# One core, five graph layers in fp32: the first dense stage and the projection as one block, the dense weights split while the tables are built

## The chip, the cores and the metric

The kernel runs on one core of a Trainium2 chip. A core has TensorE (PE in the profile), VectorE (DVE), ScalarE (ACT), GpSimd (POOL) and SyncE (SP, which here only issues transfers), each with its own queue of instructions that it takes in order. The metric is the time of one execution on the device, in microseconds. Lower is better.

## The reference, cut to what matters

1250 nodes with 1024 features, 21250 edges. The first two layers are the ones that the change touches:

```python
# layer 0: a dense matrix W, given as 21250 entries (row, col, weight) that are summed
W = zeros((1024, 1024)).at[src, dst].add(edge_weight)
x = layernorm(x + (x @ W.T + bias))

# layer 1, attention over the graph; its beginning is the projection
ms = mean(square(x), axis=-1, keepdims=True)
h  = (x * rsqrt(ms + 1e-6) * rms_w) @ W_down        # 1024 -> 256
xl = h @ Wl                                          # 256 -> 256, four heads of 64
xr = h @ Wr
# then per edge: score = att . leaky_relu(xl[src] + xr[dst]), softmax by dst, weighted sum of xl[src]
```

Behind these come the output product of layer 1 and three more dense layers that sum over the neighbours of each node. Every matrix product is done in three passes of fp32r operands: a number is split into a high part (the rounded value) and a low part (the rest), and high x high, high x low and low x high are added in PSUM.

## The kernel before, in words

Nodes are tiles of 128 rows, ten tiles (`BLOCKS`), 1280 rows with the padding. A program has five stages, each an instruction block with a barrier at its end.

1. Tables (`setup`, `build_graph`). The edges are sorted into 116 cells of 11 nodes, four cells to a batch, 29 batches. For each batch VectorE compares edge keys and sources with a row of numbers (L383, two comparisons, the one-hot tiles `build_key_hot` and `build_src_hot`), ScalarE multiplies the source one-hot tile by the edge weights (L436, eight instructions) and copies counts out of PSUM (L444), TensorE multiplies one-hot tiles (L475 counts, L484 weights) and transposes the counts (L497), and VectorE adds both to what is held (L398 weights, L392 counts). The weights are needed for the first 24 batches. SP stores each batch of weights to DRAM as `wt_d`, the transposed dense matrix (L347), and each finished tile of counts as `counts_d` (L354).
2. First dense stage (`dense_stage`, name `first`). SP loads x twice, once to be transposed and once to be added (`added`), and the 1024x1024 matrix from `wt_d` in eight blocks of 128 rows; ScalarE makes the high part of each (L658) and VectorE the low part (L665). For each tile TensorE transposes x (L757), ScalarE and VectorE split it (L775, L798), TensorE multiplies (L681), VectorE adds bias and x (L811, L816) and norms the rows (L704 to L710, with one root on ScalarE, L699), and SP stores the tile in `x1_d`. PSUM holds two tiles of transposed x and two of the result.
3. Projection (`project_stage`). SP loads the tiles of `x1_d` again, and W_down, Wl and Wr in blocks, and at the end of that queue one row of attention weights (`att_row`). For each tile: transposes (L917), split (L955, L992), sum of squares and root (L957, L959), 24 matmuls of 256 columns to `down_ps` (L681), scaling by the root (L999, L1002), two transposes (L928), split (L964, L1007), 12 matmuls to `xl_ps` and `xr_ps`, and out of PSUM with the score of the node with itself (L972 to L1024). SP stores all of it, and when eight tiles are stored it loads the own scores for the attention stage (L890, L894).
4. Attention (`attention_stage`), 5. the remaining layers (`layers_stage`). They are the same in both kernels.

No scheduler moves instructions: on each engine they stand in the order in which the code issues them, and waits on semaphores do the rest. In the dense stage transposes run one tile ahead (`skewed`), in the projection too (`unrolled`).

## Time and profile before

| | |
|---|---|
| Time, median of 3 runs | 1755.47 us (1753.26 to 1757.83) |
| Profiled execution | 1757.6 us, its span 1755.8 us |
| PE busy | 1551.4 us, 88% of the span |
| PEld (weight loads, beside PE) | 1334.5 us, 76% |
| DVE busy | 853.1 us, 49% |
| ACT busy | 455.8 us, 26% |
| POOL busy | 317.8 us, 18% |
| Mean granted clock of TensorE | 0.951 |
| Moved by DMA | 202.59 MB, 115 GB/s on average |

A line of the view by stretch gives, after the stretch, its length, the busy time of each engine with the number of its instructions, the granted clock of TensorE as a share of 2.4 GHz, the mean busy share of the 16 DMA engines and the bytes moved per second. A line of the timeline gives start, length, engine, line of the code, operation and tiles (out<-in), and in brackets how long the engine had stood idle before and which engine ended that. A line of the view by tile gives for one instruction the shortest, median and longest duration in ns.

### The profile page before, as it was taken

How to read it: one execution, taken by the hardware profiler on the slowest of the kernel's cores; microseconds unless marked ns; L12 is line 12 of the kernel's file. 1: busy time of each engine (PE TensorE's matmuls, PEld its weight loads, DVE VectorE, ACT ScalarE, POOL GpSimd, SP SyncE). 2: the span in 40 equal slices, each digit the busy share in tenths (PEclk: the TensorE clock that was granted, in tenths of full speed). 3: DMA queues.
4: the chain of work that ended last, by engine and by line, in shares of the span. 5: the costliest groups of instructions: out<-in, count | busy, mean ns of one | idle time of the engine just before them, and what ended most of it. 6: DMA issues, size and time to landing. Idle time of an engine off the chain costs nothing.

```text
span 1755.8 us, 21824 instructions
## 1 busy us (share of the span) xinstructions
PE 1551.4 (88%) x8455; PEld 1334.5 (76%) x8455; DVE 853.1 (49%) x1264; ACT 455.8 (26%) x788; POOL 317.8 (18%) x321
## 2 busy tenths in 40 slices
PE   0787998485999999976599998999999999999995
PEld 0786786474999999964488887888888888888884
DVE  6785555454688888857613335333111143233332
ACT  3673210342333333314411113113000131121110
POOL 3000000002766666505500000001000010000000
PEclk9996899697899999987899999999999999999998
DMA  0244532415444444407512223424222252232231
GB/s 11 77 117 135 187 142 79 175 55 143 129 124 135 139 124 136 120 24 273 189 54 102 89 82 118 144 99 148 103 90 78 79 198 102 93 132 102 102 115 71
DMA packets 100476, 202.59 MB, mean 115 GB/s; under 512 B 24774, under 2 KB 58846, under 8 KB 100378
## 3 DMA queue, kind: packets, MB, share of 16 engines
q1 hardware_dynamic: 77274, 126.43, 21.5%
q0 software_dynamic: 23104, 74.83, 12.4%
q8 instruction: 65, 1.06, 0.2%
q14 instruction: 33, 0.27, 0.0%
HBM read 147.29 MB, written 53.92 MB: 115 GB/s over the span
## 4 chain that ended last, share of the span: by engine, by line
PE 48%; DVE 2%; DMA 1%; ACT 1%; DVEq 1%; issue 1%; POOL 0%; SPq 0%; ACTq 0%
PE layers_y_ps L1685 30%; PE layers_sum_ps L1648 16%; PE layers_turn_ps L1667 2%; DVE layers_y L710 1%; DMA layers_raw<-in_L_gnn_W_self 1%; DVEq L1838 1%; ACT layers_w_hi L1733 1%; DMA layers_counts<-mixed_d 0%; ACT layers_plain L1759 0%; DVE layers_w_lo L1800 0%; DMA layers_counts<-counts_d 0%; DVE layers_ln_stats L704 0%; DVEq L705 0%; DVE layers_y L1837 0%; DVE layers_turned_lo L1808 0%
## 5 line engine op out<-in xcount | busy, mean ns | idle before, releaser
L1140 POOL DMA_INDIRECT attention_got<-xl_d,attention_src x200 | 214.9, 1074 | 484.6 <-DMA attention_src<-in_src_held 381.2
L1685 PE MATMUL layers_y_ps<-layers_w_hi,layers_turned_hi 128*128 128x512 f32 x840 | 268.4, 401 | 10.6 <-DVE layers_turned_lo L1808 10.6
L1808 DVE TENSOR_TENSOR layers_turned_lo<-layers_turn_ps,layers_turned_hi 128x1024 fp32r<-128x1024 f32 (+1 forms) x60 | 65.3, 1088 | 427.5 <-ACT layers_turned_hi L1743 427.5
L1685 PE MATMUL layers_y_ps<-layers_w_hi,layers_turned_lo 128*128 128x512 f32 x840 | 262.7, 394 | 0.0
L1685 PE MATMUL layers_y_ps<-layers_w_lo,layers_turned_hi 128*128 128x512 f32 x840 | 262.6, 394 | 0.0
L1648 PE MATMUL layers_sum_ps<-layers_parts_hi,layers_counts 128*128 128x512 f32 x600 | 186.7, 393 | 8.5 <-POOL layers_parts_lo L1595 5.3
L1685 PEld LDWEIGHTS layers_y_ps<-layers_w_hi,layers_turned_hi 128*128 128x128 f32 x840 | 155.9, 192 | 41.1 <-DVE layers_turned_lo L1808 12.3
L1648 PE MATMUL layers_sum_ps<-layers_parts_lo,layers_counts 128*128 128x512 f32 x600 | 186.4, 392 | 0.0
L1685 PEld LDWEIGHTS layers_y_ps<-layers_w_hi,layers_turned_lo 128*128 128x128 f32 x840 | 160.2, 191 | 34.1
L1685 PEld LDWEIGHTS layers_y_ps<-layers_w_lo,layers_turned_hi 128*128 128x128 f32 x840 | 159.9, 190 | 34.3
L1648 PEld LDWEIGHTS layers_sum_ps<-layers_parts_hi,layers_counts 128*128 128x128 f32 x600 | 113.7, 190 | 32.8 <-issue 5.7
L1743 ACT ACTIVATE layers_turned_hi<-layers_turn_ps 128x1024 fp32r<-128x1024 f32 (+1 forms) x60 | 54.9, 916 | 301.4 <-PE layers_turn_ps L1667 301.4
L1648 PEld LDWEIGHTS layers_sum_ps<-layers_parts_lo,layers_counts 128*128 128x128 f32 x600 | 113.7, 190 | 23.9
L1843 DVE TENSOR_TENSOR layers_y<-layers_y_ps,layers_side 128x1024 f32<-128x1024 f32 x50 | 61.2, 1224 | 128.3 <-PE layers_y_ps L1685 126.2
L1182 PEld LDWEIGHTS attention_score_ps<-edges_att_pick,attention_bent 128*128 128x128 f32 x800 | 106.9, 194 | 4.5
L1215 PE MATMUL attention_mix_ps<-attention_weighted,attention_hot 128*126 128x260 f32 x400 | 103.8, 401 | 5.2 <-DVE attention_weighted L1359 2.4
L1182 PE MATMUL attention_score_ps<-edges_att_pick,attention_bent 128*128 128x4 f32 x800 | 96.7, 244 | 0.0
L1263 ACT ACTIVATE attention_bent_r<-attention_bent 128x512 fp32r<-128x512 f32 x100 | 62.7, 627 | 116.0 <-DVE attention_bent L1313 87.2
L1313 DVE TENSOR_TENSOR attention_bent<-attention_message_ps,attention_scaled 128x512 f32<-128x512 f32 x100 | 68.4, 684 | 40.8 <-ACT attention_scaled L1255 40.6
L1215 PEld LDWEIGHTS attention_mix_ps<-attention_weighted,attention_hot 128*126 128x126 f32 x400 | 72.7, 193 | 18.8 <-DVE attention_weighted L1359 9.1
L1255 ACT ACTIVATE attention_scaled<-attention_message_ps 128x512 f32<-128x512 f32 x100 | 59.4, 594 | 80.9 <-PE attention_message_ps L1164 80.0
L1319 DVE TENSOR_REDUCE attention_pair_max<-attention_spread_ps 128x2 f32<-128x512 f32 x100 | 68.6, 686 | 17.9 <-PE attention_spread_ps L1188 16.4
(256 smaller groups left out, 2257.0 us busy)
## 6 DMA issues: line engine op xcount, KB each, us to landing
layers_counts<-counts_d SPq DMA_DIRECT2D x30, 640.0 KB, 3.8
attention_dst_wide<-in_dst_held SPq DMA_DIRECT2D x20, 640.0 KB, 4.7
layers_rest<-x_d SPq DMA_DIRECT2D x23, 512.0 KB, 3.5
self_d<-layers_y POOLq DMA_DIRECT2D x20, 512.0 KB, 2.9
layers_side<-self_d SPq DMA_DIRECT2D x20, 512.0 KB, 4.0
layers_x<-x_d SPq DMA_DIRECT2D x17, 512.0 KB, 4.1
layers_raw<-in_L_gnn_W_self POOLq DMA_DIRECT2D x16, 512.0 KB, 4.7
layers_raw<-in_L_gnn_W_neigh POOLq DMA_DIRECT2D x16, 512.0 KB, 4.9
```

Of the source, the lines that this page charges most:

```text
L1140: pool.indirect_dma_start(got[s][:, t, :], None, xl_d, bass.IndirectOffsetOnAxis(src[s][:, t:t + 1], 0))\
L1182: nc.tensor.matmul(score_ps[j % 2][:, 2 * q + u, :], bent[c][:, k * PAIR + u * P:k * PAIR + (u + 1) * P], g["att_pick"][:, k, :], start=(q ...
L1215: last = nc.tensor.matmul(mix_ps[j % 2][:, :, :].rearrange("p h d -> p (h d)"), hot[j % 2][:, t:t + 2, :].rearrange("p t n -> p (t n)"), w ...
L1255: nc.scalar.activation(scaled[b][:, :], message_ps[b][:, :, :].rearrange("p k e -> p (k e)"), ACT.Copy, scale=SLOPE).then_inc(scaled_ready, 1)
L1263: nc.scalar.activation(bent_r[c][:, :], bent[c][:, :], ACT.Copy).then_inc(bent_r_ready, 1)
L1313: nc.vector.tensor_tensor(bent[c][:, :], message_ps[b][:, :, :].rearrange("p k e -> p (k e)"), scaled[b][:, :], ALU.max).then_inc(bent_rea ...
L1319: nc.vector.tensor_reduce(pair_max[j % 2][:, q, :], spread_ps[i % 2][:, :, :], AX.X, ALU.max)\
L1648: last = nc.tensor.matmul(sum_ps[:, a:a + HALF], counts[:, k, :], part[:, k, a:a + HALF], start=(i == 0), stop=(i == len(order) - 1))
L1685: last = nc.tensor.matmul(y_ps[n % 2][:, a:a + HALF], rows_in[:, k, :], w[:, begin + k, a:a + HALF], start=(k == 0 and p == 0), stop=(k == ...
L1743: nc.scalar.activation(hi.rearrange("p b n -> p (b n)"), turn_ps[:, 0:width], ACT.Copy)\
L1808: nc.vector.tensor_tensor(lo.rearrange("p b n -> p (b n)"), turn_ps[:, 0:width], hi.rearrange("p b n -> p (b n)").bitcast(F32), ALU.subtract)\
L1843: nc.vector.tensor_tensor(out, product, side[:, :], ALU.add).then_inc(y_ps_free, 1)
```

## The change

The first dense stage and the projection become one block, `front_stage`. `dense_stage`, `project_stage`, `skewed`, `unrolled` and `Moves` go.

- The dense weights are loaded and split in the table stage. `w_hi` and `w_lo` live on the right side of SBUF from before the tables. SP loads block k from `wt_d` into `w_lo` when the batches that it needs are stored; two batches later ScalarE copies it to `w_hi`, and GpSimd subtracts in place.
- The host gives x a second time, turned by blocks (`x_t`), so x is not transposed on TensorE. The turned tile 0 is loaded in the table stage.
- The bias is added to x ahead of the product, and one add brings the product in.
- On TensorE tile T's dense product stands in two halves. Between them are the two transposes of the down product of tile T-2 and the eight transposes of the normed tile T-1; behind the second half are the 12 matmuls to xl and xr of tile T-2 and the 24 matmuls to `down_ps` of tile T-1. The normed tile comes from SBUF and not from DRAM.
- There is one tile `y_ps` in PSUM instead of two. `att_row` is loaded before the loop over the tiles. The first lot of own scores is for seven tiles instead of eight.
- In the table stage three small operations on the edge fields are gone or done in place.

```diff
@@ build_graph
+    weights_at = [-(-(k + 1) * P // (CELL * BATCH)) for k in range(KB)]
+    high_at = [min(at + 2, BATCHES - 2) for at in weights_at]
@@ gpsimd
+            for k in range(KB):
+                pool.wait_ge(high_made, k + 1)
+                nc.gpsimd.tensor_tensor(w_lo[:, k, :], w_lo[:, k, :].bitcast(F32), w_hi[:, k, :].bitcast(F32),
+                                        ALU.subtract).then_inc(low_made, 1)
@@ sync
+            def load_weights(k):
+                sp.dma_start(w_lo[:, k, :].bitcast(F32), wt_d[k * P:(k + 1) * P, 0:FEAT]).then_inc(raw_ready[k], 16)
+
+            sp.dma_start(xt_first[:, :, :].rearrange("p b n -> p (b n)"), rows(xt_d, 0))\
+                .then_inc(first_ready, 16)
             for b in range(BATCHES):
                 if b < WEIGHT_BATCHES:
                     sp.wait_ge(weight_out, b + 1)
+                if b in weights_at:
+                    sp.wait_ge(weight_stored, 16 * b)
+                if b < WEIGHT_BATCHES:
                     sp.dma_start(wt_d[...], g["weights_held"][...]).then_inc(weight_stored, 16)
+                if b in weights_at:
+                    load_weights(weights_at.index(b))
...
@@ scalar
+            def split_weights(k):
+                act.wait_ge(raw_ready[k], 16)
+                nc.scalar.activation(w_hi[:, k, :], w_lo[:, k, :].bitcast(F32), ACT.Copy).then_inc(high_made, 1)
+
             for b in range(BATCHES + 1):
                 if b < WEIGHT_BATCHES:
                     weigh_hot(b)
                 if b >= 1:
                     take_counts(b - 1)
+                for k in range(KB):
+                    if high_at[k] == b:
+                        split_weights(k)
@@ front_stage, tensor
+            for tile in range(BLOCKS + 2):
+                if tile < BLOCKS:
+                    multiply(tile, 0)
+                if tile >= 2:
+                    turn_down(tile - 2)
+                if 1 <= tile <= BLOCKS:
+                    turn(tile - 1)
+                if tile < BLOCKS:
+                    multiply(tile, 1)
+                if tile >= 2:
+                    multiply_down(tile - 2)
+                if 1 <= tile <= BLOCKS:
+                    multiply_turned(tile - 1)
@@ front_stage, scalar
+            split_x(0)
+            load_table(nc, g, ACT.Sqrt)
+            split_x(1)
+            for tile in range(BLOCKS + 2):
+                if tile >= 2:
+                    take_heads(tile - 2)
+                if tile < BLOCKS:
+                    norm.root(act, nc, g, tile + 1)
+                    square_sum(tile)
+                if tile == 0:
+                    act.wait_ge(s["rms_ready"], 16)
+                    for split in (w, left, right):
+                        split.high(act, nc)
+                if tile + 2 < BLOCKS:
+                    split_x(tile + 2)
+                if 1 <= tile <= BLOCKS:
+                    take_down(tile - 1)
+                if tile < BLOCKS:
+                    take_turned(tile)
@@ front_stage, vector
+            def finish(tile):
+                u = tile % 2
+                dve.wait_ge(s["bias_added"], tile + 1)
...
+                dve.wait_ge(s["multiplied"], tile + 1)
+                nc.vector.tensor_tensor(y[:, u, :], y_ps[:, :], x[:, u, :], ALU.add).then_inc(s["y_ps_free"], 1)
+                dve.drain()
+                norm.program(dve, nc, y[:, u, :], y[:, u, :], tile + 1).then_inc(s["normed"], 1)
...
+            for tile in range(BLOCKS + 2):
+                if tile < BLOCKS:
+                    finish(tile)
+                if tile >= 2:
+                    take_heads(tile - 2)
+                if 1 <= tile <= BLOCKS:
+                    scale_down(tile - 1)
+                if tile == 0:
+                    for split in (w, left, right):
+                        split.low(dve, nc)
+                    dve.wait_ge(s["att_ready"], 16)
+                    add_bias(1)
+                if tile + 2 < BLOCKS:
+                    split_x(tile + 2)
+                    add_bias(tile + 2)
+                if 1 <= tile <= BLOCKS:
+                    take_down(tile - 1)
+                if tile < BLOCKS:
+                    take_turned(tile)
```

The order on ScalarE in the middle of the table stage before; `build_src_weight` is the scaled one-hot tile of a batch, `build_counts` the counts of the batch ahead of it:

```order
L436 ACTIVATE build_src_weight<-build_src_hot,build_edge_weight 128x128 x8
L444 ACTIVATE build_counts<-build_count_ps 110x512
L436 ACTIVATE build_src_weight<-build_src_hot,build_edge_weight 128x128 x8
L444 ACTIVATE build_counts<-build_count_ps 110x512
L436 ACTIVATE build_src_weight<-build_src_hot,build_edge_weight 128x128 x8
```

The same place in the changed kernel, where `dense_w_lo` holds the raw block of weights:

```order
L450 ACTIVATE build_src_weight<-build_src_hot,build_edge_weight 128x128 x8
L458 ACTIVATE build_counts<-build_count_ps 110x512
L462 ACTIVATE dense_w_hi<-dense_w_lo 128x1024
L450 ACTIVATE build_src_weight<-build_src_hot,build_edge_weight 128x128 x8
L458 ACTIVATE build_counts<-build_count_ps 110x512
```

One copy of 128x1024 has come between two batches, and this at each third batch, eight times. On SP's queue the same stretch reads now:

```order
L360 DMA wt_d<-held_weights_held 110x4x128 x2
L369 DMA counts_d<-held_counts_t 1280x1x128
L360 DMA wt_d<-held_weights_held 110x4x128
L350 DMA dense_w_lo<-wt_d 128x1024
L360 DMA wt_d<-held_weights_held 110x4x128 x2
```

The load of a block stands behind the store of counts and the store of one more batch.

TensorE at the beginning of a tile of the projection before; `project_dt_ps` takes the transposed down product, `project_xt_ps` the transposed next tile:

```order
L928 MATMUL project_dt_ps<-all_ident,project_down 128x128 x2
L917 MATMUL project_xt_ps<-all_ident,project_x 128x128 x8
L681 MATMUL project_xl_ps<-project_left_hi,project_dt_hi 128x256
```

TensorE in the changed kernel, tile 2, up to the first matmul of the heads; `front_y_ps` is the dense product, `front_yt_ps` the transposed normed tile:

```order
L755 MATMUL front_y_ps<-dense_w_hi,front_xt_hi 128x512 x16
L755 MATMUL front_y_ps<-dense_w_lo,front_xt_hi 128x512 x8
L778 MATMUL front_dt_ps<-all_ident,front_down 128x128 x2
L765 MATMUL front_yt_ps<-all_ident,front_y 128x128 x8
L755 MATMUL front_y_ps<-dense_w_lo,front_xt_hi 128x512 x8
L755 MATMUL front_y_ps<-dense_w_hi,front_xt_lo 128x512 x16
L593 MATMUL front_xl_ps<-front_left_hi,front_dt_hi 128x256
```

Both transposes have moved into the middle of a dense product, and 24 matmuls of 512 columns now stand between them and the heads that need the split of what they turned.

## Rows read from the trace of the kernel before

**Rows 1.** Busy time by stretch: length, engines, granted clock, DMA share and GB/s

```profile
0.00:167.85 167.85, 106.38 (x845) 101.19 (x845) 123.86 (x197) 88.99 (x230) 14.82 (x13) 0.94 0.27 75
167.85:181.27 13.42, 3.94 (x16) 3.17 (x17) 2.53 (x3) 3.34 (x4) 0.00 (x0) 0.50 0.90 346
181.27:300.12 118.85, 118.43 (x544) 97.91 (x544) 63.35 (x79) 17.70 (x24) 0.00 (x0) 0.98 0.36 129
300.12:313.80 13.68, 0.00 (x0) 0.00 (x0) 8.03 (x9) 0.50 (x2) 0.00 (x0) 0.67 0.30 105
...
325.25:337.51 12.26, 0.01 (x2) 0.01 (x1) 1.30 (x4) 0.19 (x1) 0.00 (x0) 0.64 0.85 332
337.51:407.75 70.24, 57.72 (x428) 51.94 (x428) 38.50 (x82) 30.07 (x64) 0.00 (x0) 0.97 0.21 57
407.75:420.45 12.70, 0.22 (x2) 0.16 (x2) 2.02 (x5) 0.66 (x2) 0.00 (x0) 0.61 0.51 103
```

**Rows 2.** Waits from 300 to 430 us: who for whom, total, times, longest

```profile
DVE project_rms L999 <- DMA project_att_row<-in_L_gnn_att: 10.8, 1, 10.8
```

**Rows 3.** The chain that ended last, by time, from 1102.99 us

```profile
1102.99 0.87 PE layers_turn_ps L1667 x8
1103.87 10.90 PE layers_y_ps L1685 x48
```

**Rows 4.** Timeline of PE in the projection, two matmuls 17 apart

```profile
349.89 0.28 PE L681 MATMUL project_down_ps<-project_down_lo,project_xt_hi 128*128 128x256 f32 x1
...
351.89 0.28 PE L681 MATMUL project_down_ps<-project_down_hi,project_xt_hi 128*128 128x256 f32 x1
```

**Rows 5.** Timeline of DVE, last tile of the dense stage

```profile
300.23 1.23 DVE L811 TENSOR_TENSOR first_y<-first_y_ps,first_bias 128x1024 f32<-128x1024 f32 x1 [5.26 <-PE first_y_ps L681]
...
305.03 0.81 DVE L710 TENSOR_SCALAR first_y<-first_y,first_ln_mean_var,first_ln_rstd 128x1024 f32<-128x1024 f32 x1
```

**Rows 6.** Timeline of DVE, heads and scaling in the projection

```profile
342.90 0.42 DVE L1014 TENSOR_TENSOR project_xr_lo<-project_xr_ps,project_xr_hi 128x256 fp32r<-128x256 f32 x1 [0.62 <-ACT project_xr_hi L972]
...
345.08 0.15 DVE L999 RECIPROCAL project_rms<-project_rms 128x1 f32<-128x1 f32 x1
345.38 0.48 DVE L1002 TENSOR_SCALAR project_down<-project_down_ps,project_rms 128x256 f32<-128x256 f32 x1
```

**Rows 7.** Timeline of DVE and of ACT in the table stage

```profile
64.98 0.69 DVE L398 TENSOR_TENSOR held_weights_held<-build_weight_ps,held_weights_held 110x512 f32<-110x512 f32 x1 [0.82 <-PE build_weight_ps L484]
...
67.09 1.22 DVE L383 TENSOR_TENSOR build_src_hot<-edges_iota,build_edge_src 128x1024 fp32r<-128x1024 f32 x1
...
72.88 0.69 DVE L398 TENSOR_TENSOR held_weights_held<-build_weight_ps,held_weights_held 110x512 f32<-110x512 f32 x1 [0.81 <-PE build_weight_ps L484]
...
74.01 1.06 DVE L383 TENSOR_TENSOR build_key_hot<-edges_iota,build_edge_key 128x880 fp32r<-128x880 f32 x1
...
70.70 0.57 ACT L444 ACTIVATE build_counts<-build_count_ps 110x512 f32<-110x512 f32 x1
72.10 2.45 ACT L436 ACTIVATE build_src_weight<-build_src_hot,build_edge_weight 128x128 f32<-128x128 f32 x8 [0.83 <-DVE build_src_hot L383]
```

**Rows 8.** SP's queue at the fifth batch; all count stores: us to landing

```profile
66.22 0.64 SPq L354 DMA_DIRECT2D counts_d<-held_counts_t  x1
66.90 0.72 SPq L347 DMA_DIRECT2D wt_d<-held_weights_held  x1
...
counts_d<-held_counts_t SPq DMA_DIRECT2D x10, 640.0 KB, 4.6
```

**Rows 9.** The raw weight blocks of the dense stage, by tile

```profile
L658 ACT ACTIVATE first_w_hi<-first_w_raw x8: 1056/1058/1063, 178.8 to 191.0; 128x1024 fp32r<-128x1024 f32 x8
...
DMA to landing us min/median/max: 3.4/7.2/10.6
```

**Rows 10.** POOL's timeline, and DVE's L1800 from 863 to 870 us

```profile
863.82 2.40 POOL L1595 TENSOR_TENSOR layers_parts_lo<-layers_plain,layers_parts_hi 128x1024 fp32r<-128x1024 f32 x1 [2.90 <-ACT layers_parts_hi L1762]
...
L1800 DVE TENSOR_TENSOR layers_w_lo<-layers_raw,layers_w_hi x2: 1226/1900/2574, 864.7 to 867.4; 128x1024 fp32r<-128x1024 f32 x2
```

523 lines of the change are left out of this document (212 added, 311 removed).

## The prediction

> **What bounds the kernel now.** I read the granted clock and busy time by stretch first [rows 1]. They cut the part that the change touches into four pieces. Up to 167.85 us the tables are built. Up to 181.27 us, 13.42 us, TensorE waits for the dense weights: it has 3.94 us of transposes, while the DMA engines are 90% busy. Up to 300.12 us it multiplies without a gap, 118.43 of 118.85 us. Then come 13.68 us without one matmul, in which the last tile is normed, stored and loaded again. The projection starts at 313.80 us, stands still for 12.26 us in front of 337.51, and runs to 407.75 us with PE busy for 57.72 of 70.24 us. A last 12.70 us ends in the attention stage. So from 167.85 to 420.45 us there are 252.60 us, and the reader should see three holes in TensorE's work and one stretch in which it is filled to 82%.
>
> The view of waits names the second hole: VectorE waited 10.8 us for a row of attention weights [rows 2], a load that stands on SP's queue behind eight tiles of x, and everything after it on VectorE waits too. The rest of the kernel, after 420.45 us, runs the same instructions in both kernels, and its stages begin with a barrier, so what is gained in front of it is kept and I leave it at zero.
>
> **The front, part by part.** The new block is priced by TensorE's row of work, tile by tile, and each wait by VectorE's.
>
> Prices. 48 matmuls of 512 columns take 10.90 us and 8 transposes 0.87 us [rows 3]. A matmul of 256 columns costs (351.89 - 349.89) / 17 = 0.118 us from start to start [rows 4]. The norm ran from 300.23 to 305.84 us, 5.61 us [rows 5]; one of its two adds of 1.23 us goes (the bias is added to x beforehand), which leaves 4.3 us. VectorE's part of the two heads takes 345.08 - 342.90 = 2.2 us and scaling the down product 345.86 - 345.08 = 0.8 us [rows 6].
>
> 1. Start. The weights are already split and the turned x of tile 0 is loaded in the table stage, so TensorE waits for one ScalarE copy of 1.06 us [rows 9]: 1.1 us instead of 13.42 us. The copy for the low half (a pass that comes third) and the loads of bias and x lie beside tile 0, as does a 128x1024 add.
> 2. Tile 0: 10.90 us, and 2.0 us more for the clock. In the stretch before the dense stage it was 0.50, that is 1.2 GHz, and the projection, which begins after a hole, has 0.97 over 70.24 us, some 2.1 us lost [rows 1]. Sum 12.9 us.
> 3. There is one y_ps now instead of two, so tile 1 waits for VectorE's add of 1.23 us [rows 5] and two semaphores: 1.5 us. From tile 2 on 24 matmuls or more of the projection stand in between, and this costs nothing.
> 4. Tile 1 with its transposes: 11.8 us. Then TensorE wants the split of y(0). VectorE stands at 4.3 us (norm) after tile 0's product, ScalarE squares and roots for some 1.6 us, twelve small splits of 0.42 us follow, 5.0 us, and then four operations of 1.23 us: 4.3 + 1.6 + 0.4 + 5.0 + 4.9 = 16.2 us, where TensorE is at 1.5 + 11.8 = 13.3 us. A wait of 3 us, estimate 3.3 (between 0 and 6). Then 24 x 0.118 = 2.8 us.
> 5. Tiles 2 to 9: 10.90 + 0.87 + 0.25 for two transposes + 36 x 0.118 = 16.3 us each, 130.2 us. What could make it wait is the two transposes in the middle of tile T, which need the scaled down product of T-2. VectorE gives it 4.3 (norm) + 0.3 + 2.2 (heads) + 0.8 + 0.3 for semaphores = 7.9 us after the product of T-1. TensorE comes for it 36 x 0.118 = 4.2 us and half a product, 5.5 us, later: 9.7 us. It holds with 1.8 us to spare. In all VectorE has about 12 us of work in 16.3 and ScalarE about 5.
> 6. Tail. After the last product, M, nothing covers the chains: two transposes and eight after scaling at M + 8.1, to M + 9.3; high and low part of y(9), 2.4 us; 24 matmuls, 2.8 us at 2.4 GHz and 5.7 us at 1.2; scaling 0.8; transposes and splits 1.3; 12 matmuls 1.4 to 2.8; then heads, stores, loads of the own scores and the barrier, 12.7 us as before [rows 1], perhaps 1 less, since SP is no longer late with the first lot of own scores. M + 28 to M + 34, I take 30, of which 4.2 us is already in point 5: 25.8 us.
>
> Sum: 1.1 + 12.9 + 1.5 + 11.8 + 3.3 + 2.8 + 130.2 + 25.8 = 189.4 us against 252.60: 63.2 us less. The bounds are 184 us (no wait in point 4, a short tail) and 197 us (both long). What goes is 12.3 us at the start, 13.7 between the stages, 12.3 for the attention row, 8.7 us of transposes of x, 12.5 us of PE's gaps inside the projection, and some matmuls at half clock; what is late next is the tail.
>
> **The table stage pays for it.** It gains eight loads of 512 KB on SP's queue, eight copies on ScalarE and eight subtractions on GpSimd, and its loop has little room. In two batches (one even, one odd) VectorE adds weights at 64.98 us, adds counts, compares until 68.31 us, and 4.57 us later, at 72.88 us, the product comes back from ScalarE and TensorE [rows 7]. This loop takes 7.90 us and is never waited for by anything shorter: what delays ScalarE's scaling or VectorE's compare delays all batches of the same parity. ScalarE is free at 71.27 us and scales again at 72.10 us, so 0.83 us of room for a copy of 1.06 us [rows 7, 9].
>
> When does the raw block land? SP issues counts at 66.22 us and weights at 66.90 us [rows 8], and the load would go third, at 67.6 us. The counts land 4.6 us after issue, at 70.8 us [rows 8]; behind them are 732 KB, at 346 GB/s [rows 1] 2.1 us: 72.9 us. ScalarE, in order, waits 1.6 us, copies, is free at 74.0 us, and scales 1.9 us late. GpSimd subtracts from 74.0 to 76.4 us: its operation took 2.40 us at 863.82 us. VectorE's compares begin at 74.01 us. Beside that GpSimd operation a VectorE subtraction of the same kind (two inputs in SBUF) took 2574 ns instead of 1226 [rows 10], it waited for GpSimd's end, and the compares read two tensors in SBUF as well. That makes them 1.4 to 2.4 us late. Both delays fall in the same two batches, so the larger counts: 2.1 us a block. The eighth copy comes when no scaling is left (24 of the 29 batches have one), and the seventh half so: 6.5 x 2.1 = 13.6 us. Bounds: data early and no blocking 0.3 us a block, 2 us in all; waiting and a whole GpSimd operation one after the other 3.5 us x 7 = 24.5 us. I take 13.6 us, the value by the nearest rows. The tail of the table stage (degrees, no splitting) hides the rest; three small operations that go and one drain that comes at 42 us cancel.
>
> The Trainium skill, "SBUF — State Buffer", section "Who interferes with whom", says that a VectorE instruction with two SBUF inputs contends with a GpSimd instruction that reads SBUF, and that the one that issues first blocks the other for its whole length. The row of 2574 ns agrees; that the compares are blocked too no row here shows. By that rule a block costs nothing when VectorE's compare happens to be first and a whole GpSimd operation when it isn't, which would put the table stage anywhere from 3 to 17 us.
>
> **Sum.** 63.2 - 13.6 = 49.6 us. The profiled execution took 1757.6 us (span 1755.8), so 1708.0; the median of the runs shown is 1755.47, 2.1 less, so 1705.9. I say 1706 us.
>
> **Rivals.**
> A. The table stage hardly feels it: the raw blocks land before 71.3 us or the compares are not blocked, 4 us in all. For: the copy nearly fits ScalarE's 0.83 us of room, and who blocks whom is a matter of phase. Against: counts of 640 KB go ahead of each load. 1757.6 - 63.2 + 4 - 2.1 = 1696 us.
> B. TensorE waits in each tile of the front. For: the scaled down product is only 1.8 us early, by a chain over three engines in which each semaphore counts. If it is 3.8 us longer, each of eight tiles waits 2 us: 1706 + 16 = 1722 us. Against: every link is from a row, and VectorE is idle a quarter of the time.
> C. Slower: the loads in the table stage land as late as the worst one of the present weights, 10.6 us after issue [rows 9], at 78.2 us instead of 71.27. ScalarE then holds the loop for 6.9 + 1.06 - 0.83 = 7.2 us a block, and 2.4 us of GpSimd follow: 9.6 us x 7 = 67 us, more than the 63.2 saved: 1757.6 + 4 - 2.1 = 1759 us. It decides from 9.0 us a block on. Against: those loads queued behind 2 MB of others, here 860 KB are ahead.
> D. The change does not do what it says: x_t, split weights and the lag of one and two tiles are in the order of instructions, so only a barrier or a wait that I missed could undo it, and then the time is B's or worse.
>
> **How the numbers follow.** My forecast with a table stage 8 to 20 us longer: 0.57, its own range 1698 to 1714. A 0.22, B and D 0.15, C 0.03, better than A (a shorter tail with it) 0.03. The range goes from the best front with a table stage near A's, 1757.6 - 68.6 + 3 - 2.1 = 1690, to the worst front with the dearest table stage, 1757.6 - 55.6 + 24.5 - 2.1 = 1724. A measurement here tells 0.3%, some 5 us, from no change: faster by more than that 0.95, within it 0.01, slower 0.04.
>
> **What the new profile would show.** Right: the table stage ends at 178 to 184 us; the first dense matmul comes 1.1 us behind; the dense products follow each other at 16.3 us from tile 2 on with no idle of TensorE before the transposes in the middle; one hole of about 1.5 us after tile 0 and one of 3 us in tile 1; 30 us from the last product to the attention stage. In the table stage, compares of over 2 us beside GpSimd's subtractions, and ScalarE waiting for the raw weights. Wrong: a table stage that ends before 172 us (A) or after 195 us (C), a cadence of over 17 us (B), a mean clock in the front under 0.95, or an attention stage whose length changes by more than 3 us.

## The result, and the profile after

The changed kernel takes 1726.33 us (median of 8 runs, 1722.88 to 1731.48) against 1755.24 us for the kernel before on the same chip (8 runs, 1751.34 to 1762.08). The ratio is 0.9835, 95% interval 0.9816 to 0.9855. It is faster, by 29 us, where 49.6 us were forecast, and 2.3 us above the upper end of the range.

The profiled execution has a span of 1730.6 us, 25.2 us less than before. Three marks divide it: the load of ScalarE's root table in the tail of the table stage, the first instruction of ScalarE in the dense stage, and the table load that begins the attention stage. Timeline of ACT, the changed kernel:

```profile
195.71 1.28 ACT L473 ACT_TABLE_LOAD   x1
202.93 1.06 ACT L810 ACTIVATE front_xt_hi<-dense_xt_first 128x1024 fp32r<-128x1024 f32 x1 [1.21 <-PEq L94]
...
394.17 1.28 ACT L292 ACT_TABLE_LOAD   x1 [9.43 <-PEq L94]
```

And of the kernel before:

```profile
160.65 1.28 ACT L452 ACT_TABLE_LOAD   x1
...
167.85 0.20 ACT L292 ACTIVATE all_table_loaded<-all_one 128x1 f32<-128x1 f32 x1 [1.15 <-PEq L94]
...
420.45 1.28 ACT L292 ACT_TABLE_LOAD   x1 [11.91 <-PEq L94]
```

- Table stage: 195.71 - 160.65 = 35.1 us longer. The forecast said 13.6, its upper bound 24.5.
- Front: 394.17 - 202.93 = 191.2 us instead of 252.60, 61.4 us less. The forecast said 63.2.
- From the attention stage on: 1336.4 instead of 1335.4 us.

35.1 - 61.4 + 1.0 = -25.3, the difference of the spans but for rounding. The profiled execution took 1732.35 us, 6 us more than the median; by the medians, 28.9 us apart, the table stage would be some 31 us longer (61.4 - 1.0 - 28.9 = 31.5, an estimate). So the front came as forecast and the table stage did not, and the experiments are about the table stage. The same stretches by busy time, of the changed kernel (columns as in [rows 1]):

```profile
45.00:150.00 105.00, 82.10 (x565) 79.85 (x566) 69.50 (x75) 62.68 (x184) 13.76 (x5) 0.82 0.34 96
150.00:202.93 52.93, 42.70 (x269) 40.98 (x267) 36.15 (x40) 19.71 (x47) 7.71 (x3) 0.69 0.40 118
202.93:394.17 191.24, 171.46 (x940) 146.63 (x940) 110.22 (x184) 52.20 (x104) 0.00 (x0) 0.96 0.38 120
```

and of the kernel before:

```profile
45.00:150.00 105.00, 87.98 (x760) 85.15 (x761) 85.99 (x102) 71.39 (x218) 0.00 (x0) 0.99 0.36 98
```

In the same 105 us TensorE did 565 matmuls instead of 760, and its granted clock was 0.82 instead of 0.99. No term of the forecast has that clock. The waits of the changed kernel from 30 to 205 us (who for whom, total, times, longest):

```profile
DVE held_weights_held L414 <- PE build_weight_ps L505: 43.9, 18, 5.1
ACT build_src_weight L450 <- DVE build_src_hot L399: 40.9, 18, 4.0
ACT dense_w_hi L462 <- DMA dense_w_lo<-wt_d: 22.0, 8, 4.0
...
PE build_weight_ps L505 <- ACT build_src_weight L450: 19.0, 12, 3.6
```

The third line is the new wait, ScalarE for the raw block, 2.75 us each time on average. Around the first block ScalarE reads:

```profile
67.28 2.45 ACT L450 ACTIVATE build_src_weight<-build_src_hot,build_edge_weight 128x128 f32<-128x128 f32 x8 [0.31 <-DVE build_src_hot L399]
69.63 0.57 ACT L458 ACTIVATE build_counts<-build_count_ps 110x512 f32<-110x512 f32 x1
72.68 1.06 ACT L462 ACTIVATE dense_w_hi<-dense_w_lo 128x1024 fp32r<-128x1024 f32 x1 [2.48 <-DMA dense_w_lo<-wt_d]
73.65 2.43 ACT L450 ACTIVATE build_src_weight<-build_src_hot,build_edge_weight 128x128 f32<-128x128 f32 x8
```

and TensorE behind it:

```profile
66.54 3.34 PE L505 MATMUL build_weight_ps<-build_src_weight,build_key_hot 128*110 128x128 f32 x16 [1.50 <-ACT build_src_weight L450]
...
73.41 0.99 PE L496 MATMUL build_count_ps<-build_src_hot,build_key_hot 128*110 128x128 f32 x8
76.14 2.73 PE L505 MATMUL build_weight_ps<-build_src_weight,build_key_hot 128*110 128x128 f32 x16 [1.74 <-ACT build_src_weight L450]
...
81.41 1.73 PE L496 MATMUL build_count_ps<-build_src_hot,build_key_hot 128*110 128x128 f32 x8
82.94 3.70 PE L505 MATMUL build_weight_ps<-build_src_weight,build_key_hot 128*110 128x128 f32 x16
...
110.76 3.19 PE L505 MATMUL build_weight_ps<-build_src_weight,build_key_hot 128*110 128x128 f32 x16 [3.51 <-ACT build_src_weight L450]
```

ScalarE's waiting widens a hole in TensorE's row. Behind the first late copy it is little, 1.74 us where the hole at 66.54 us, before any late copy, was already 1.50; behind the third, at 110.76 us, it is 3.51. The clock falls to the lower of its two levels, 1.2 GHz: the next count matmuls take 1.73 us instead of 0.99 and the sixteen weight matmuls 3.70 instead of 2.00. It falls once, for part of the sixteen at 66.54 us (3.34 us), ahead of all late copies. VectorE waits for the weight matmuls (43.9 us in all), its compares are late, and ScalarE and TensorE wait for those. VectorE at the same place, with GpSimd's first subtraction from 73.83 to 76.18 us:

```profile
74.40 2.71 DVE L399 TENSOR_TENSOR build_key_hot<-edges_iota,build_edge_key 128x880 fp32r<-128x880 f32 x1
```

The compare of 1.06 us takes 2.71 us, as forecast. Who begins first decides: at 108.28 and 124.14 us a compare began 0.2 us ahead of GpSimd's subtraction, kept its 1.22 us, and the subtraction took 3.26 and 3.22 us instead of 2.35. In sum over the stage the compares are 11.5 us longer than before.

### The profile page after: what moved, and what is told of

It reads as the page before. It is cut to its first block, busy times and chain, and to the rows that moved or that the text cites. A ratio compares the mean times of both kernels' runs of the same rounds, so it can differ in the third digit from the quotient of the medians.

```text
span 1730.6 us, 21543 instructions
## 1 busy us (share of the span) xinstructions
PE 1556.0 (90%) x8375; PEld 1342.1 (78%) x8375; DVE 852.4 (49%) x1256; ACT 455.1 (26%) x786; POOL 337.5 (20%) x329
## 4 chain that ended last, share of the span: by engine, by line
PE 49%; DVE 2%; ACT 1%; DMA 1%; DVEq 1%; issue 1%; POOL 0%; POOLq 0%; ACTq 0%
PE layers_y_ps L1614 30%; PE layers_sum_ps L1577 16%; PE layers_turn_ps L1596 2%; DVE layers_y L622 1%; DMA layers_raw<-in_L_gnn_W_self 1%; ACT layers_w_hi L1662 1%; DVEq L1767 1%; DVE layers_w_lo L1729 0%; ACT layers_plain L1688 0%; DMA layers_raw<-in_L_gnn_W_up 0%; DVE layers_turned_lo L1737 0%; DVE layers_ln_stats L616 0%; DVEq L617 0%; ACT layers_ln_rstd L611 0%; DVE layers_y L1772 0%
## 5 line engine op out<-in xcount | busy, mean ns | idle before, releaser
L1614 PE MATMUL layers_y_ps<-layers_w_hi,layers_turned_hi 128*128 128x512 f32 x840 | 268.4, 401 | 12.9 <-DVE layers_turned_lo L1737 11.4
L1614 PEld LDWEIGHTS layers_y_ps<-layers_w_hi,layers_turned_hi 128*128 128x128 f32 x840 | 155.6, 191 | 43.9 <-DVE layers_turned_lo L1737 13.4
L1144 PEld LDWEIGHTS attention_mix_ps<-attention_weighted,attention_hot 128*126 128x126 f32 x400 | 72.7, 193 | 18.8 <-DVE attention_weighted L1288 9.2
L505 PE MATMUL build_weight_ps<-build_src_weight,build_key_hot 128*110 128x128 f32 x384 | 64.2, 337 | 19.2 <-ACT build_src_weight L450 19.0
```

The lines of the kernel that those rows point to most:

```text
L505: last = nc.tensor.matmul(weight_ps[s][:, c * P:(c + 1) * P], key_hot[s][:, 2 * c + t, :].bitcast(F32), src_weight[s][:, 2 * c + t, :], st ...
L1144: last = nc.tensor.matmul(mix_ps[j % 2][:, :, :].rearrange("p h d -> p (h d)"), hot[j % 2][:, t:t + 2, :].rearrange("p t n -> p (t n)"), w ...
L1614: last = nc.tensor.matmul(y_ps[n % 2][:, a:a + HALF], rows_in[:, k, :], w[:, begin + k, a:a + HALF], start=(k == 0 and p == 0), stop=(k == ...
```

## The experiments

Two suspects were on the table, and a third to exclude: ScalarE held by the late raw block, together with the fall of the clock; GpSimd's subtraction blocking VectorE's compares; and the eight loads themselves, on SP's queue and in DMA. In what follows the end of the table stage is told by the start of ScalarE's root table load, 160.65 us before and 195.71 us in the changed kernel.

**Copies later, by one line.** The split of block k two batches later:

```diff
-    high_at = [min(at + 2, BATCHES - 2) for at in weights_at]
+    high_at = [min(at + 4, BATCHES - 1) for at in weights_at]
```

> The changed kernel with one number changed: ScalarE copies a block of dense weights four batches after it could be loaded instead of two (the last one after batch 28). The raw block has then long landed. Theory W (ScalarE held for the late block is what costs in the table stage, with TensorE's clock falling in the hole): the waits of ScalarE for the raw block, 2.3 to 4.0 us each in the changed kernel, go, and the table stage ends at about 180 instead of 202.7 us, time about 1704. Theory L (GpSimd's eight subtractions, which block VectorE's comparisons, are the cost): the stage keeps most of its length, 195 us or more, time 1719 or more.

Measured: 1698.25 us (1696.16 to 1700.52), ratio 0.966 (0.963 to 0.969). Table load and attention stage in its timeline of ACT:

```profile
163.47 1.28 ACT L473 ACT_TABLE_LOAD   x1
...
361.33 1.28 ACT L292 ACT_TABLE_LOAD   x1 [9.50 <-PEq L94]
```

ScalarE waits for no raw block any more, the clock from 45 to 150 us is 1.00, and the table stage is 32.2 us shorter than in the changed kernel, more than the 23 us that theory W gave it. The front keeps its 190.6 us. The same instructions, with eight of them moved, give 28 us by the medians.

**No subtraction.** As the changed kernel, GpSimd's eight subtractions left out.

```diff
-            for k in range(KB):
-                pool.wait_ge(high_made, k + 1)
-                nc.gpsimd.tensor_tensor(w_lo[:, k, :], w_lo[:, k, :].bitcast(F32), w_hi[:, k, :].bitcast(F32), ...
```

> The changed kernel without GpSimd's eight subtractions (the low parts of the dense weights stay the raw weights; this part of the computation is left out). Theory L: VectorE's comparisons are all 1.07 and 1.22 us again, and the table stage ends near 180 us, time about 1704. Theory W: only the 13 us by which the comparisons are longer in sum at most go, less where ScalarE is late anyway: table stage at 192 to 200 us, time 1716 to 1724.

Measured: 1720.18 us (1718.97 to 1722.3), ratio 0.9791 (0.9761 to 0.982). Its table load:

```profile
188.90 1.28 ACT L469 ACT_TABLE_LOAD   x1
```

The compares are back at 1.06 and 1.22 us, the clock from 45 to 150 us is 0.85, and ScalarE waits 24.7 us for the raw blocks. The lock is real and worth 6 us by the medians. As the main cause it is refuted.

**Splits behind the loop.** Loads where the change puts them, all copies from batch 24 on, six low parts on VectorE at the end and two on GpSimd.

```diff
+    high_at = [24, 24, 25, 25, 26, 26, 28, 28]
...
+            low_weights(range(3))
             for b in range(BATCHES - TURN_LAG, BATCHES):
                 add_counts(b)
+            low_weights(range(3, 6))
```

> The loads stay in the table loop; ScalarE's copies come when no batch is left to scale (batches 24 to 28, two at a time), six subtractions are VectorE's behind its last comparison and between its last additions, two GpSimd's. If splitting inside the loop is the whole cost (W and L together) and the loads alone cost nothing, the table stage ends at 168 to 170 us, as before the change, and the time is 1726 - 34 = 1692. If the loads themselves (rival Q: queue and DMA traffic) carry a part, the loop is longer by that part before batch 24: 5 us of it would give 1697.

Measured: 1700.34 us (1699.48 to 1702.05), ratio 0.9676 (0.9648 to 0.9705); table load at 160.23 us, clock 1.00 from 45 to 150 us. The loads in the loop cost nothing that can be seen. It is 8 us above the 1692 us that I expected, and what it loses, against the first experiment too, is at the end, where the two engines lock each other. Its timeline of DVE:

```profile
156.60 7.70 DVE L425 TENSOR_TENSOR dense_w_lo<-dense_w_lo,dense_w_hi 128x1024 fp32r<-128x1024 f32 x3
...
165.27 3.48 DVE L425 TENSOR_TENSOR dense_w_lo<-dense_w_lo,dense_w_hi 128x1024 fp32r<-128x1024 f32 x3
```

and its timeline of POOL:

```profile
156.43 5.66 POOL L344 TENSOR_TENSOR dense_w_lo<-dense_w_lo,dense_w_hi 128x1024 fp32r<-128x1024 f32 x2 [114.42 <-ACT dense_w_hi L470]
```

VectorE's three subtractions take 7.70 us beside GpSimd's two and 3.48 us alone.

**Weights split in the front.** No load, copy or subtraction of them in the table stage; the new block begins with them, and tile 0 is multiplied block by block as they arrive.

```diff
+            for k in range(KB):
+                sp.dma_start(w_lo[:, k, :].bitcast(F32), wt_d[k * P:(k + 1) * P, 0:FEAT]).then_inc(dense_raw[k], 16)
...
+                if tile == 0:
+                    passes = [(part, k) for k in range(KB) for part in range(3)]
```

> Neither loads nor splits of dense weights in the table stage: they stand at the beginning of the front block, as in the kernel before, with tile 0 multiplied block by block as they come. The front block is otherwise the changed one. The table stage should end at 167 to 168 us; tile 0's product ends 26.7 us after it instead of 16, so the front takes 191.8 + 11 = 203 us: 1726 - 35 + 11 = 1702. This measures the front alone: 252.6 us before, 203 expected. If the table stage stays long without any of the three, neither W nor L nor Q is right.

Measured: 1703.28 us (1701.02 to 1709.79), ratio 0.97 (0.9664 to 0.9737). Table load at 160.73 us; the front then takes 368.69 - 167.93 = 200.8 us, 9.6 more than with weights that are ready. So the whole idea of moving the split into the table stage is worth 7 us with the subtractions between the compares (1696.25 us, below) and minus 23 us where the change puts it (1726.33).

**Is it the clock?** Copies two batches behind the load cost 28 us, ScalarE's late raw blocks being the start of it. How much is the wait itself, how much the clock that falls in the hole? The waits must stay and the clock must not fall. A first try: as the changed kernel, with eight more 128x128 matmuls on TensorE in each of the 24 batches with weights, just before it waits for the scaled tiles.

```diff
+                    for c in range(8):
+                        nc.tensor.matmul(filler_ps[:, 0:P], g["ident_r"][:, :], g["ident_r"][:, :],
+                                         start=True, stop=True)
                     pe.wait_ge(weighted_ready, b + 1)
```

> The changed kernel, but in each of the first 24 batches TensorE does eight more 128x128 matmuls (into a PSUM tile that nobody reads) before it waits for the scaled one-hot tiles. If a lower clock of TensorE is what makes each late raw block dear (the 16 weight matmuls take 3.7 us instead of 2.0 us), the extra work fills the hole, the clock in 45 to 150 us rises from 0.82 to over 0.92, the weight matmuls fall from a mean of 337 to under 300 ns, and the table stage ends near 192 us instead of 202.8: about 1716 us. If only the waiting of ScalarE counts, the extra matmuls (0.5 to 1.0 us a batch) gain nothing and add up to 10 us: 1726 to 1736 us. ScalarE still waits 2.2 to 3 us for each raw block under both.

Measured: 1723.01 us (1716.79 to 1727.01), ratio 0.9807 (0.9775 to 0.9839), clock 0.95. Its profiled execution lies 15 us below that of the changed kernel, its median 3 us, and its interval overlaps that of the changed kernel: inconclusive. A second try, with three matmuls of 128x512 in each place, and the changed kernel once more beside it:

```diff
+                    for _ in range(3):
+                        nc.tensor.matmul(filler_ps[:, :], g["ident_r"][:, :],
+                                         src_hot[s][:, 0:4, :].rearrange("p t n -> p (t n)"),
+                                         start=True, stop=True)
```

> The changed kernel, with three more matmuls of 128x512 in each of the 24 batches with weights, before TensorE waits for the scaled tiles (0.7 us a batch, about what its hole there is in the undisturbed loop). ScalarE still waits 2.2 to 4 us for each raw block. In the tail such matmuls kept the clock at 1.00. If the fallen clock is the larger part of the 28.5 us that early copies cost, the clock from 45 to 150 us is 0.97 or more, sixteen weight matmuls take 2.0 us throughout, the table load comes at 178 to 183 us instead of 195.7, and the time is 1708 to 1716 us. If ScalarE's waiting alone is the cost and the clock only a sign of it, the table load stays at 190 us or more and the time at 1722 to 1735 us.

> The changed kernel itself once more, beside it on the same chip, since its runs spread over 9 us: 1722 to 1731 us, clock from 45 to 150 us between 0.80 and 0.88, table load at 190 to 197 us.

Measured: 1723.97 us (1715.87 to 1727.41), ratio 0.9808 (0.9779 to 0.9838), for the first; 1725.74 us (1718.83 to 1728.79), ratio 0.9832 (0.9805 to 0.9859), for the changed kernel. The expected clock of 0.97 didn't come, it is 0.89. TensorE of the first shows why:

```profile
73.29 0.91 PE L502 MATMUL build_filler_ps<-build_src_hot,all_ident_r 128*128 128x512 f32 x3
77.22 3.75 PE L510 MATMUL build_weight_ps<-build_src_weight,build_key_hot 128*110 128x128 f32 x16 [3.02 <-ACT build_src_weight L451]
```

The hole behind the late copy is still 3.02 us long, and the clock falls in it. So this kernel doesn't separate the two causes either. The changed kernel's second profile does say one thing: its table load comes at 189.05 us, 6.7 us before that of the first profile and just before the expected 190, with the clock falling in fewer batches. The next kernel fills that hole and no more: 15 matmuls of 128x512 (3.4 us) in the batch whose scaling stands behind a late copy; and another does so without the three in the other batches.

```diff
-                    for _ in range(3):
+                    for _ in range(15 if b - 1 in high_at else 3):
```

> As the kernel with three 128x512 matmuls in each batch, but 15 of them (3.4 us) in the batch whose scaling stands behind a late copy, so that the hole that ScalarE's wait opens in TensorE's row is filled and ScalarE still waits. Clock from 45 to 150 us 0.97 or more. If the clock is a third to a half of the 25 to 28 us of early copies, the table load comes at 180 to 185 us and the time is 1711 to 1717 us. If the waits alone are the cost, 188 us or more and 1722 us or more. The fillers are 3 us in front of weights that wait anyway and should cost under 0.5 us each time.

> The same, without the three fillers in the other batches. If the holes behind late copies are what brings the clock down, 0.95 or more from 45 to 150 us and the same time as the kernel above within 3 us; if the ordinary holes of the loop suffice (in the changed kernel the first weight matmuls at the lower clock, 3.34 us at 66.54 us, stand before any late copy), the clock stays below 0.92 and the time above 1718 us.

Measured: 1713.58 us (1707.69 to 1715.49), ratio 0.9745 (0.9717 to 0.9772), and 1714.51 us (1711.36 to 1717.49), ratio 0.9753 (0.9728 to 0.9779). The first of the two by stretch:

```profile
45.00:150.00 105.00, 101.54 (x777) 93.68 (x776) 74.31 (x89) 68.08 (x201) 19.48 (x6) 1.00 0.41 114
```

Its wait (view of waits):

```profile
ACT dense_w_hi L463 <- DMA dense_w_lo<-wt_d: 23.2, 8, 3.8
```

And in its timeline of ACT:

```profile
179.44 1.28 ACT L474 ACT_TABLE_LOAD   x1
```

ScalarE waits 23.2 us for the raw blocks, as long as in the changed kernel. The clock is 1.00, and the kernel, with 39 us of fillers more on TensorE, is 12 us faster. One rival is left: the order of subtractions and compares has shifted too, and the compares are only 3.7 us longer than in the kernel before, where in the changed kernel it was 11.5 (8.2 in its second profile). The kernel with three fillers in every batch answers it. Its compares are 4.3 us longer and its ScalarE waits 23.7 us, both much as here, its clock is 0.89, and it takes 1723.97 us. With wait and lock alike, the clock from 0.89 to 1.00 is worth 10 us. The clock is therefore a cause and no mere sign. Its fall costs 12 us by the medians (1713.58 against 1725.74 to 1726.33), 15 us by the ratios, which compare each kernel with the kernel before on its own chip. A part of it may have gone by way of the lock, and the fillers may cost a little; neither was measured by itself. What is left, 179.44 - 160.65 = 18.8 us, is the waits, the lock and what the fillers cost. The second kernel, with TensorE's ordinary holes open again, has the clock at 0.98: it is mostly the holes behind the late copies that bring it down, though the first lower batch of the changed kernel behind the start, 3.34 us at 66.54 us, stands before any of them.

**One batch later instead of two.**

```diff
+    high_at = [min(at + 3, BATCHES - 2) for at in weights_at]
```

> The changed kernel with the copies three batches behind the load instead of two: one batch (3.6 to 4.3 us) later, against a wait for the raw block of 2.2 to 4.0 us. If the wait is the cause, it is gone already here: no wait of ScalarE for the raw weights, clock 1.00 in 45 to 150 us, table stage ends near 171 us, about 1699 us. If the position of the copy in the loop matters beside the wait, it stays 5 to 15 us above the kernel with four batches.

Measured: 1698.58 us (1697.0 to 1703.24), ratio 0.9658 (0.9627 to 0.9688). ScalarE waits for two of the eight raw blocks, 2.5 us in all, the clock is 0.98, the table load comes at 165.63 us. One batch is enough: between two and three batches lie 28 us, between three and four nothing that can be told. 

**The lock by itself.** The first experiment without the subtractions, and the first experiment with them cut in halves of 512 columns, each behind a compare:

```diff
+                for h in range(2):
+                    pool.wait_ge(hot_ready, min(high_at[k] + 2 + h, BATCHES))
+                    part_lo = w_lo[:, k, h * HALF:(h + 1) * HALF]
...
```

> As the kernel with the copies four batches behind the load instead of two (1698.25 us), and with GpSimd's eight subtractions left out (the low half of the dense weights is then wrong). That prices the lock alone, with nothing else holding the loop. The compares there were 3.3 us longer in all; if that lies on the loop, the table stage ends near 167.5 instead of 170.5 and the time is about 1695 us. If it lies in VectorE's slack, 1698 us.

> As the kernel with the copies four batches behind the load, but GpSimd subtracts each block in two halves of 512 columns, the first issued behind the compares two batches later, the second behind those three batches later, so that none runs beside a compare. If the lock is one on the two-input compares alone, they fall back to 1.06 and 1.22 us and the time is that of the kernel without subtractions, about 1695 us. If VectorE's adds with one input in PSUM and one in SBUF are held as well, they lengthen (from 0.69 and 0.61 us) and the time stays at 1698 us or more.

Measured: 1695.28 us (1692.63 to 1700.2), ratio 0.9644 (0.9618 to 0.9669), without; 1696.25 us (1690.43 to 1697.75), ratio 0.9641 (0.9615 to 0.9667), between the compares. Table loads, without and then with:

```profile
160.44 1.28 ACT L469 ACT_TABLE_LOAD   x1
```

```profile
160.91 1.28 ACT L477 ACT_TABLE_LOAD   x1
```

The lock costs 163.47 - 160.44 = 3.0 us where nothing else holds the loop, by the table loads and by the medians (1698.25 against 1695.28), though the intervals of the two ratios overlap; the compares are 3.4 us longer in sum. Placing the halves gets 2.6 us back by the table loads. A longer compare is not the same as a longer stage: with the copies three batches behind, the compares are 8.5 us longer in sum, and the time is that of the first experiment. In the second kernel VectorE's add stands beside GpSimd's half:

```profile
80.16 1.29 POOL L347 TENSOR_TENSOR dense_w_lo<-dense_w_lo,dense_w_hi 128x512 fp32r<-128x512 f32 x1 [38.26 <-DVE build_src_hot L403]
...
80.69 0.69 DVE L418 TENSOR_TENSOR held_weights_held<-build_weight_ps,held_weights_held 110x512 f32<-110x512 f32 x1 [0.69 <-PE build_weight_ps L509]
```

It takes its 0.69 us as always. This add, with one input in PSUM, is not held; the compares, with both in SBUF, are. A table load at 160.91 us against 160.65 before says that eight loads, copies and subtractions can be had for next to nothing. The kernel ran once more:

> The kernel with the subtractions between the compares once more, on the same chip as the one above: 1696 us, table stage ends at 168.2 us, clock 0.50 in its last 18 us.

Measured: 1695.34 us (1694.68 to 1696.41), ratio 0.965 (0.9633 to 0.9668). Its table load comes at 161.94 us, so the eight blocks cost 0.3 to 1.3 us, and the halves get 1.5 to 2.6 us of the lock back. It is 31 us faster than the changed kernel and 62 us faster than the kernel before on the same chip.

**The clock of the tail.** In that kernel the last 18 us of the table stage run at 0.50 (before too, from about 148 us on). First I filled them with 128x128 matmuls: eight behind the counts and eight behind the transposes of the batches without weights, 16 at the end, 16 in front of the first dense product.

```diff
+                if b >= WEIGHT_BATCHES:
+                    fill(8)
                 if b >= 1:
                     turn_cells(b - 1)
+                if b >= WEIGHT_BATCHES:
+                    fill(8)
...
```

> As the kernel with the subtractions between the compares (1696.25 us; its clock is 0.50 from 150 to 170 us, counts of eight matmuls take 1.75 instead of 0.97 us there, ten degree matmuls 2.27 instead of 1.25, and the first 16 matmuls of tile 0 take 6.16 us). In the last five batches, which have no weights, TensorE does eight more 128x128 matmuls behind the counts and eight behind the transposes, 16 at the end of the table stage, and 16 before the first dense matmul. If the low clock follows TensorE's idle time, the clock in 150 to 170 us rises above 0.9, the steps of the tail shrink (about 0.8 x 3 for counts, 0.4 x 3 for transposes, 3.0 for degrees), tile 0 begins at full clock and gains 1.5 to 2.3 us: table stage ends near 165 us, about 1690 us. If VectorE's chain sets the tail, or the extra matmuls (2.1 us a batch) take what the clock gives, 1694 to 1698 us.

Measured: 1713.3 us (1708.94 to 1716.84), ratio 0.9749 (0.9728 to 0.977), 18 us worse. Its tail by stretch:

```profile
150.00:160.00 10.00, 9.70 (x59) 9.43 (x59) 5.49 (x7) 1.19 (x2) 2.55 (x2) 0.63 0.38 120
160.00:170.00 10.00, 9.85 (x50) 9.69 (x49) 2.44 (x3) 1.54 (x2) 2.50 (x2) 0.50 0.22 66
```

Its timeline of PE:

```profile
151.48 1.08 PE L537 MATMUL build_filler_ps<-all_ident_r 128*128 128x128 f32 x8 [0.15 <-PE build_count_ps L501]
...
152.77 1.95 PE L537 MATMUL build_filler_ps<-all_ident_r 128*128 128x128 f32 x8
```

TensorE is 97 to 98% busy by the profile and the clock falls all the same, and stays down. The theory that it is idle time alone that brings the clock down has failed here. Next, each eight became four matmuls of 128x512, and in a second kernel two:

```diff
-    nc.tensor.matmul(filler_ps[:, 0:P], g["ident_r"][:, :], g["ident_r"][:, :], start=True, stop=True)
+    nc.tensor.matmul(filler_ps[:, :], g["ident_r"][:, :], w_hi[:, 0, 0:HALF], start=True, stop=True)
```

> As the kernel with the filled tail (1713.3 us; its clock fell to 0.50 at 152 us with TensorE 97% busy, and eight fillers took 1.95 instead of 1.08 us), but each eight matmuls of 128x128 are four of 128x512, which at full clock should take about the same 0.9 to 1.0 us. If what matters is how much TensorE streams and not how busy the profile shows it, the clock stays above 0.9 from 150 us on, the table stage ends at 165 to 168 us and the time is 1690 to 1695 us. If the clock falls because the weight matmuls in fp32 end at 146 us, whatever stands in their place, it is 0.50 again, the table stage ends near 185 us and the time is 1710 to 1715 us.

> The same with two matmuls of 128x512 in each place, four at the end and four in front of the first dense matmul. If streaming keeps the clock, half may do or not: with the clock up, 1690 us, since it adds 1 us a batch and not 2; with the clock at 0.50, about 1700 us.

Measured: 1697.83 us (1691.68 to 1699.74), ratio 0.966 (0.9638 to 0.9682), with four; 1694.47 us (1694.38 to 1699.0), ratio 0.9657 (0.9637 to 0.9676), with two. The kernel with four, by stretch:

```profile
155.00:160.00 5.00, 4.85 (x30) 4.03 (x31) 3.72 (x5) 1.96 (x3) 1.45 (x2) 1.00 0.01 3
160.00:165.00 5.00, 4.85 (x34) 4.25 (x33) 1.14 (x2) 1.88 (x2) 2.36 (x2) 1.00 0.43 131
```

and in its timeline of PE:

```profile
152.87 1.18 PE L538 MATMUL build_filler_ps<-dense_w_hi,all_ident_r 128*128 128x512 f32 x4
```

Same places, much the same busy share, almost the same time in each place (1.18 against 1.08 us): 1.00 instead of 0.50. So the fall is not bound to the end of the weight matmuls either. But it pays nothing: the fillers take up what the clock returns, and with two of them the table load comes at 159.56 us, 1.35 us earlier, while tile 0 still begins low (5.13 us for its first 16 matmuls). The time can't be told from that of the kernel without fillers. My expected gain of 5 us was wrong.

## Why the prediction was right or wrong

**The front** (forecast 189.4 us, measured 191.2). Its steps, on TensorE and VectorE of the changed kernel:

```profile
204.04 5.31 PE L755 MATMUL front_y_ps<-dense_w_hi,front_xt_hi 128*128 128x512 f32 x16 [2.89 <-ACT front_xt_hi L810]
...
220.44 5.51 PE L755 MATMUL front_y_ps<-dense_w_hi,front_xt_hi 128*128 128x512 f32 x16 [3.62 <-DVE front_y L890]
...
237.56 3.90 PE L755 MATMUL front_y_ps<-dense_w_hi,front_xt_hi 128*128 128x512 f32 x16
...
254.10 3.90 PE L755 MATMUL front_y_ps<-dense_w_hi,front_xt_hi 128*128 128x512 f32 x16
...
214.82 4.39 DVE L939 MEMSET heads_summed<- 63x5200 f32 x1 [1.02 <-issue]
219.14 1.15 DVE L890 TENSOR_TENSOR front_y<-front_y_ps,front_x 128x1024 f32<-128x1024 f32 x1
...
365.93 1.23 DVE L890 TENSOR_TENSOR front_y<-front_y_ps,front_x 128x1024 f32<-128x1024 f32 x1 [3.41 <-PE front_y_ps L755]
```

1. Start: 204.04 - 202.93 = 1.1 us, as forecast, in place of the 13.42 us of [rows 1].
2. Tile 0 with the half clock: 216.8 - 204.04 = 12.8 us, forecast 12.9.
3. The hole after tile 0: 3.6 us, forecast 1.5. The add was not late by a semaphore: VectorE was clearing `heads_summed` for 4.39 us. I had costed TensorE's and VectorE's rows for the tiles and left out a memset that stands in the same queue.
4. Tile 1: 237.56 - 220.44 = 17.1 us, forecast 17.9. The wait of 3.3 us was 0.3, the bound below; but tile 1 began at the lower clock (5.51 us for 16 matmuls instead of 3.90), which I had only for tile 0. Two misses that cancel.
5. Cadence: 254.10 - 237.56 = 16.54 us, forecast 16.3, the same in every tile to the last, and no idle time of TensorE before the two transposes in the middle. Sixteen dense matmuls take 3.74 us from start to start, 0.234 us each, where 10.90 / 48 = 0.227 [rows 3]. That is the 0.3 us. Why they stand 7 ns further apart wasn't tried. Rival B, a wait in each tile, is refuted.
6. Tail: 394.17 - 365.93 = 28.2 us from the last product, forecast 30 (28 to 34).

**The table stage** (forecast 13.6 us, measured 35.1 in the profiled execution, some 31 by the medians) is where the prediction failed. The step reads "Both delays fall in the same two batches, so the larger counts: 2.1 us a block". By the table load of ScalarE, where the kernel before has 160.65 us:

| | with subtractions | without |
|---|---|---|
| copies two batches behind the load | 195.71 and 189.05 | 188.90 |
| the same, hole filled, clock 1.00 | 179.44 | |
| copies four batches behind | 163.47 | 160.44 |

Loads and copies by themselves cost nothing (160.44 us). The lock by itself costs 3.0 us. The waits, with what the fillers and a changed lock add, cost 179.44 - 163.47 = 16.0 us, and the fall of the clock 9.6 to 16.3 in the profiles, 12 by the medians. 3 + 16 + 12 = 31.

- The waits were undersized: 16.0 us are 2.5 us a block for 6.5 blocks (or 2.3 for seven), where ScalarE was to be 1.9 us late. The landing of the block was right, forecast 72.9 us, and ScalarE starts at 72.68; but it had been free since 70.2 and not since 71.27 us. The phase of the loop in [rows 7] was not the phase in the changed kernel.
- "So the larger counts" was wrong. If the wait of 1.9 us a block covered the lock, leaving out the subtractions would give next to nothing in the changed kernel. It gave 6 us by the medians (1726.33 to 1720.18), and 3 us where nothing waits (1698.25 to 1695.28). How the 18.8 us of the kernel with the clock kept divide between wait and lock is not shown more closely: waits with the clock kept and no subtractions were not run. 18.8 against 13.6 makes these two points 5.2 us of the miss.
- The rest, 12 us or more, is a term that the sum did not have. In the loop before, the holes of TensorE in front of the weight matmuls were 1.03 us at most and the clock was 0.99. With ScalarE late they reach 3.6 us, and the clock falls to 0.82. The sixteen weight matmuls lie on the path that closes the loop, so 1.7 us more of them should be 1.7 us more of loop. In the changed kernel eleven of the 24 batches have more than 2.5 us for them, in its second profile nine, the first batch (3.75 us, before too) included. Ten batches behind the first are 14.9 us longer in sum, which fits the 12 to 16 us. It fits the spread between executions too, of which two were profiled. With the 1.8 us of the front and the 1.0 us behind it, 5.2 and 12.7 us make up the 20 us between 1706 and 1726.33.
- [rows 1] gave the levels: 0.50 in the stretch behind the table stage. I used it for tile 0, where it came true, and not for the loop.
- The bound of 24.5 us, wait and subtraction one after the other, held for what it contained (18.8 us). It lacked the clock.
- The lock itself was sized well for one compare: 2.71 us for one of 1.06 where "over 2 us" was expected. The Trainium skill, "SBUF — State Buffer", section "Who interferes with whom", says that a VectorE instruction with two SBUF inputs contends with a GpSimd instruction that reads SBUF, that the order of issue decides who blocks, and that one with at most one SBUF input, outside the 2-port modes, does not contend. The traces agree on each: the compare at 74.40 us waits for GpSimd (2.71 us), GpSimd at 108.45 us for the compare (3.26 us), and the add from PSUM stays at 0.69 us.

Of the rivals, C named the right thing with the wrong size: ScalarE holding the loop for a late raw block. It wanted loads of 10.6 us after issue. ScalarE started on the first at 72.68 us, 6.1 us after the issue of its load (66.58 us), and the loop lost about half of C's 9.6 us a block, 31.5 / 6.5 = 4.8 us. A, a table stage that hardly feels it, is what the kernel with the moved copies does: 1696 us forecast, 1696.25 measured with the subtractions between the compares; that it fits so closely is partly luck, since the stage is 0.3 to 1.3 us longer where A had 4, and the front 1.8 us dearer than forecast. The forecast sign, faster, held.

## What to carry to other kernels

An instruction added to a loop that several engines close is priced by its place and not by its length: put where its data has surely landed, eight loads, copies and subtractions cost 0.3 to 1.3 us; one batch of difference in the place of the copies was 28 us (1726.33 against 1698.58). Before costing a wait in such a loop, ask what TensorE's granted clock does in the hole, because at half the clock the loop is longer too; here that was some 12 of 31 us. And when an engine's row of work is added up for a moved stage, go through everything in its queue, memsets for later stages too.

## What the runs showed of the hardware that I had not expected

- Waits of ScalarE of 2.2 to 4.0 us, once in three batches, and the holes behind them took TensorE's granted clock from 0.99 to 0.82 over 105 us; 16 weight matmuls at the lower level took 3.70 instead of 2.00 us. With those holes filled it was 1.00.
- TensorE's busy share does not tell its clock. With matmuls of 128x128 added it was 97% busy or more from 150 to 185 us, and the clock fell to 0.50 and stayed there; with matmuls of 128x512 in the same places, also 97% busy from 155 to 165 us, it stayed at 1.00.
- GpSimd and VectorE together were slower at the subtractions than VectorE alone: three took 7.70 us beside two of GpSimd (5.66 us), and 3.48 us alone, by which five would be 5.8 us (an estimate).
